# A two-layer gated cross-attention and expert block on eight cores: router logits from raw rows, paired chunks, another order of work

## The chip, the cores and the metric

One Trainium2 chip, eight cores, one program on each, with no exchange between them. The metric is the device time of the slowest core in microseconds, from one launch. The names of the engines here: PE is the tensor engine, DVE the vector engine, ACT the scalar engine, POOL the general one, SP the one that issues most transfers.

## What is computed

`x` is 4 x 512 rows of 128. The context has 4 x 32 rows. Two layers follow one another, each an attention over the context and an expert network, each added through the tangent hyperbolic of a gate. The masks, biases and shapes are left out here.

```python
x = x + tanh(g_xattn[0]) * attention0(layernorm(x), ctx)       # 16 heads of 8
x = x + tanh(g_ffn[0])   * ffn0(layernorm(x))
x = x + tanh(g_xattn[1]) * attention1(ctx, layernorm(x))       # queries from x
x = x + tanh(g_ffn[1])   * ffn1(layernorm(x))

# ffn0: 8 experts, each takes the 2048 / 8 = 256 rows of all 2048 that are best for it
Sm = softmax(xf @ Wr + br);  G, idx = top_k(Sm.T, n_tok // 8)
y.at[idx].add(G * (silu(tokens @ W_up[group] + b_up) @ W_down + b_down))

# ffn1: 16 routed experts of width 64, each row takes 4 of them, and 2 shared ones
probs = softmax(xt @ router_w.T);  topk_p, topk_i = top_k(probs, 4)
shared + einsum(gelu(xt @ routed_up) * gate, routed_down)      # gate = 0 where not chosen
```

## The kernel before

Each core owns 256 rows. For the choice of rows in ffn0 it needs the router's probabilities of all 2048 rows, so it computes the whole of attention0 for all four batches (b = 0 to 3, its own first) and everything behind it for its own 256 rows only (two tiles of 128, j = 0 and 1).

The work of each engine is an order written out by hand in the dictionary `ORDER`, a list of steps `name:a:b`, and each engine runs its list strictly in turn. Semaphores tie the lists together. The eight banks of PSUM (`TP, PQ, SM0, SM1, ST0, ST1, PV, SU`) are handed from step to step: `may_fill` lets PE write a bank once its last content was read, `is_full` lets a reader start, `is_read` waits for the reader. The steps that matter here:

- front: `K`, `WQ`, `KW` (keys and query weights folded into one matrix, by PE, then copied as `KR` and `KW` by ACT and DVE), `WR` (the router's weights centred and multiplied with the output weights), `V` (values).
- for each batch b of layer one: `LS:0:b` statistics and `LA:0:b` normalisation on DVE, `RS:0:b` the deviation on ACT; `LN:0:b` transposes on PE and ACT copies to `XR` and `XT`; `SM:t:b` scores of tile t for the maxima (PE, L694 and L695; DVE reduces, L1076; banks SM0 and SM1 in turn); `NM`, `NT` the negated maxima to rows; `ST:0:b` scores and exponentials (L718, L721, L519); `PV:0:b` products with the values and sums (L755, L761); `WG` weighing on DVE; `O:0:b` output projection together with the router's logits (L775, L778).
- the choice of rows for ffn0 (`R0`, `RM`, `RP`, `PX`, `TT`, `PR`, `CM`, `RK`, `CS`, `FL`), beside ffn0's products `UP0` and `DN`, and `Z:0`, `Z:1`, the sum of the gated experts for the two own tiles.
- layer two, own rows only: `LN:2`, `SM:4`, `NT:1`, `ST:1`, `PV:1`, `O:1` (attention1), then `LN:3` and the router product `R1` (L902), the gates `GA` on DVE, turned to rows by `TG`; `UP1:c` (L920, Gelu L607) for nine chunks of 128 hidden units; `SG:c` spreads the gates over the chunk (L927), DVE multiplies (L1285); `DN1:c` (L942) accumulates into banks SM0 and SM1 on top of what `O:1` left there; `FA` and the output transfers.
- `M0:0:b` and `M1:0:0` turn the masks into rows on DVE (L1125). `M1` waits for `mask_in[2]`, the transfer of `mask1`. `WD` scales the second layer's down weights on ACT (L595) and waits for `dn1_in`.
- `ID:n:p` are p idle products on PE with zeros. The order has six of them, at the start.

SP issues the transfers in a fixed order: EARLY weights, the first mask, MASKING weights, X of batch 1, the transposed rows of batch 0, PROJECT weights, and so on; the last are `w_down` in three parts, then `mask1`, `wdn1`, `wup1`. ACT issues the gates and X of batch 0 at the start. An activation table is loaded on ACT whenever a step needs another set (L447); the first tanh and the switch behind it have loads of their own (L437, L440).

## Time and profile before

| | us |
|---|---|
| median of 3 runs | 127.05 (126.94 to 129.38) |
| the profiled execution | 128.96 |
| its span on the slowest core (5) | 127.2 |
| the spans of the eight cores | 123.5 to 127.2 |
| PE busy on core 5 | 110.9 (87%) |
| DVE, ACT, POOL busy | 78.3, 65.7, 10.8 |

The span runs from a core's first instruction to its last. A window of the profile gives the busy time of each engine, then the granted clock of PE as a share of the full one. The column of the granted clock is 1.00 from the start of the records on; a change is known only from the first one noted.

### The profile page before, as it was taken

The numbers are of one execution on the slowest core, as the hardware profiler recorded it, in microseconds if no ns is written. First come the engines' busy times: TensorE is split into PE (matmuls) and PEld (weight loads), VectorE is DVE, ScalarE is ACT, GpSimd is POOL, SyncE is SP. The second block draws the span as 40 slices with busy tenths as digits, with TensorE's granted clock in tenths as the row PEclk, the third lists the DMA queues.
The fourth block names the chain that finished last, engine by engine and source line by source line (L and its number), as shares of the span: only waits on it lengthen the run. The fifth ranks groups of instructions, "written<-read, shape, count | busy, mean of one in ns | idle before, by whom it ended". The sixth has DMA issues, their size and how long they took to land.

```text
span 127.2 us, 1812 instructions; the slowest of 8 cores (123.5 to 127.2 us)
## 1 busy us (share of the span) xinstructions
PE 110.9 (87%) x579; PEld 70.8 (56%) x579; DVE 78.3 (62%) x278; ACT 65.7 (52%) x137; POOL 10.8 (9%) x20
## 2 busy tenths in 40 slices
...
GB/s 39 201 288 224 324 321 298 185 114 268 128 0 0 0 3 0 0 5 0 0 0 3 5 0 0 0 0 0 0 0 5 0 0 3 0 0 0 5 0 41
DMA packets 7720, 7.82 MB, mean 61 GB/s; under 512 B 662, under 2 KB 6366, under 8 KB 7711
## 3 DMA queue, kind: packets, MB, share of 16 engines
...
HBM read 7.57 MB, written 0.13 MB: 61 GB/s over the span
## 4 chain that ended last, share of the span: by engine, by line
PE 78%; ACT 6%; DVE 5%; DMA 5%; issue 3%; ACTq 0%; DVEq 0%
PE bank L718 11%; PE bank L860 8%; PE bank L942 6%; PE bank L920 5%; DMA X<-in_x 5%; PE bank L694 5%; PE bank L755 4%; PE bank L695 4%; PE bank L848 4%; PE bank L778 3%; PE bank L761 3%; PE bank L775 3%; PE bank L721 3%; PE bank L927 2%; PE bank L671 2%
## 5 line engine op out<-in xcount | busy, mean ns | idle before, releaser
L718 PE MATMUL bank<-XT,KW 128*128 128x512 f32 x32 | 16.7, 605 | 0.0
L1076 DVE TENSOR_REDUCE mx<-bank 128x16 f32<-128x512 f32 x18 | 12.2, 689 | 5.5 <-PE bank L695 5.4
L519 ACT ACTIVATE PT<-bank 128x512 f32<-128x512 f32 x16 | 9.5, 595 | 5.7 <-PE bank L721 5.7
L694 PE MATMUL bank<-KR,XR 128*128 128x512 f32 x18 | 10.3, 590 | 2.3 <-ACT XR L468 1.6
L447 ACT ACT_TABLE_LOAD x9 | 11.5, 1283 | 0.2
L860 PE MATMUL bank<-wdn,MID 128*128 128x256 f32 (+1 forms) x48 | 11.5, 384 | 0.0
L920 PE MATMUL bank<-XT,wup 128*128 128x256 f32 x18 | 8.6, 608 | 1.6 <-ACT PT L607 1.6
L860 PEld LDWEIGHTS bank<-wdn,MID 128*128 128x128 f32 (+1 forms) x48 | 8.8, 190 | 1.6 <-issue 0.5
L607 ACT ACTIVATE PT<-bank 128x256 f32<-128x256 f32 x9 | 3.3, 383 | 11.2 <-PE bank L920 11.2
L1106 DVE TENSOR_TENSOR AT<-bank,AT 128x512 f32<-128x512 f32 (+1 forms) x6 | 3.3, 552 | 8.8 <-ACT AT L535 8.8
L1285 DVE TENSOR_TENSOR PT<-bank,PT 128x256 f32<-128x256 f32 x8 | 3.2, 422 | 8.9 <-PE bank L927 8.9
L505 ACT ACTIVATE shift<-bank 32x512 bf16<-32x512 bf16 (+1 forms) x6 | 2.9, 475 | 11.2 <-PE bank L704 11.2
L942 PE MATMUL bank<-wdn,PT 128*128 128x128 f32 x36 | 8.2, 392 | 0.0
L718 PEld LDWEIGHTS bank<-XT,KW 128*128 128x128 f32 x32 | 5.6, 189 | 4.5 <-ACT PT L519 3.0
L695 PE MATMUL bank<-W,shift 128*128 128x512 bf16 x18 | 8.1, 448 | 0.0
L942 PEld LDWEIGHTS bank<-wdn,PT 128*128 128x128 f32 x36 | 6.8, 281 | 1.3 <-issue 1.3
L405 POOL TENSOR_SCALAR XBT<-XBT,bo_col 128x512 f32<-128x512 f32 x4 | 6.4, 1590 | 11.5 <-DMA XBT<-in_x_t 11.5
L694 PEld LDWEIGHTS bank<-KR,XR 128*128 128x128 f32 x18 | 3.9, 215 | 5.8 <-ACT XR L468 2.0
L848 PE MATMUL bank<-XT,wup 128*128 128x256 f32 (+1 forms) x24 | 6.8, 387 | 0.0
L775 PE MATMUL bank<-W,XBT 128*128 128x136 f32 x32 | 6.4, 280 | 0.3 <-ACT PRW L577 0.3
L1169 DVE SCALAR_TENSOR_TENSOR beats<-PRW,P,W 128x256 bf16<-128x256 f32 x16 | 6.5, 475 | 0.0
L778 PE MATMUL bank<-W,AT 128*128 128x136 f32 x32 | 6.4, 282 | 0.1
...
## 6 DMA issues: line engine op xcount, KB each, us to landing
...
```

Source lines behind the costliest of these rows:

```text
L447: act.preload_act_table_set(name)
L519: act.activation(PT[:, b % 2, c, :], bank[k][:], ACT.Exp).then_inc(read_out[k], 1)
L694: pe.matmul(bank[k][:], rows, KR[:, at, :], start=True, stop=False)
L695: fill(k)(pe.matmul(bank[k][:], masks, w16("mask_rows"), start=False, stop=True))
L718: pe.matmul(bank[k][:], KW[:, b, r], XT[:, b % DEPTH, :], start=True, stop=False)
L775: pe.matmul(o, XBT[:, S * b + 128 * j:S * b + 128 * j + 128], w("ident", E0), start=True, stop=False)
L778: ins = pe.matmul(o, AT[:, b % 2, t], w("wo0", E0), start=False, stop=True)
L848: fill(k)(pe.matmul(bank[k][0:fn, 0:OWN], wup[:, g, f0:f0 + fn], XT1[:, 0, :], start=True, stop=True))
L860: ins = pe.matmul(bank[k][:, 2 * D * (g % 2):2 * D * (g % 2) + 2 * D], MID[0:rows_in, NF * g + f, 128 * j:128 * j + 128], wdn[0:rows_in, f ...
L920: fill(k)(pe.matmul(bank[k][:, 0:OWN], wup1[:, 128 * c:128 * c + 128], XT1[:, 2, :], start=True, stop=True))
L942: ins = pe.matmul(bank[MAX1[j]][:, 0:D], HG[:, c, 128 * j:128 * j + 128], wdn1[:, c, :], start=False, stop=last, skip_group_check=True)
L1076: dve.tensor_reduce(mx[:, at, :], bank[k][:].rearrange("p (h k) -> p h k", h=H), AX_X, ALU.max)\
```

## The change

1. **Router logits of layer two from raw rows.** `X2B`, the rows ahead of attention1, are transposed (step `XT:0:j`, PE and ACT). `O:1:j` then multiplies them with `[wr1, ident]` and the attention with `[wowr1, wo1]`, 144 columns wide: the first 16 are logits of the centred router, the other 128 the rows. `wowr1` and the centred `wr1` come from two new parts of `WR` (2 and 3); `wr1` now stands ahead of `ident` among the EARLY weights. The product `R1` on PE is gone. On DVE `R1` reads the logits from the bank of `O:1`; ACT's `R1` scales by the deviation inside the exponential and sums at the same time. The gates are divided by their sum after the choice of four.
2. **Paired chunks.** `UP1` and `SG` work on two chunks of 128 hidden units in one bank, with one Gelu of 512 columns and one product on DVE of 512. There are five `UP1` (the last is single) and four `SG`.
3. **Tanh of the gates** as 1 - 2 / (exp(2g) + 1): the exponential on ACT, the rest in step `TH` on DVE, and one table load less at the start.
4. **Transfers.** The host lays X out by partition, so a partition's four rows are one piece of 2 KB and not four of 512 bytes. SP waits for the EARLY weights before it issues X of batch 1 and all that follows. PROJECT goes ahead of the transposed rows of batch 0. The rest of SP's order is unchanged.
5. **Another order** in all four lists. On DVE `M1:0:0` comes right behind `V:0:0` of layer one (before: behind `M0:0:3`), and ACT's `WD` behind `LN:0:2`. On PE all `UP1` and `SG` but for one come ahead of `DN1`. `ID` no longer waits for later marks and stands only at the start, six products as before.

The lists are shown in part (the first and last lines).

```diff
+XW, XW1 = D + E0, D + R1
...
+IDLE_BANKS = (SU, SU, SU, SU, SU, SU, SU, SU, PV, PV, PV, PV, SU, SU, ST0, TP)
...
 ORDER = {
     "tensor": """
-        ID:0:6 K:0:0 WQ:0:0 WR:0:0 KW:0:0 LN:0:0 SM:0:0 SM:1:0 SM:2:0 SM:3:0 WR:1:0 V:0:0 NT:0:0 ST:0:0 LN:0:1
-        PV:0:0 SM:0:1 SM:1:1 LN:0:2 SM:2:1 SM:3:1 O:0:0 SM:0:2 SM:1:2 NT:0:1 ST:0:1 LN:0:3 PV:0:1 SM:2:2
-        LN:1:0 SM:3:2 PR:0:0 SM:0:3 UP0:0:0 UP0:1:0 SM:1:3 PR:1:0 SM:2:3 NT:0:2 UP0:2:0 SM:3:3 UP0:3:0 O:0:1
...
-        LN:2:1 SM:4:1 NT:1:0 ST:1:0 NT:1:1 ST:1:1 PV:1:0 PV:1:1 O:1:0 O:1:1 LN:3:0 LN:3:1 R1:0:0 R1:0:1
-        UP1:0:0 UP1:3:0 UP1:8:0 UP1:7:0 TG:0:0 DN1:8:0 UP1:2:0 SG:0:0 SG:3:0 UP1:1:0 UP1:6:0 SG:7:0 DN1:3:0
-        SG:2:0 DN1:0:0 SG:1:0 UP1:5:0 SG:6:0 DN1:2:0 UP1:4:0 SG:5:0 SG:4:0 DN1:1:0 DN1:6:0 DN1:5:0 DN1:4:0
-        DN1:7:0""",
...
+        ID:0:6 K:0:0 WR:0:0 WQ:0:0 KW:0:0 LN:0:0 V:0:0 SM:0:0 SM:1:0 LN:0:1 SM:2:0 SM:3:0 SM:0:1 SM:1:1 NT:0:0
+        ST:0:0 PV:0:0 SM:2:1 LN:0:2 WR:1:0 SM:3:1 WR:2:0 SM:0:2 O:0:0 NT:0:1 ST:0:1 LN:1:0 PV:0:1 SM:1:2
+        PR:0:0 SM:2:2 UP0:0:0 UP0:1:0 PR:1:0 LN:0:3 SM:3:2 UP0:2:0 UP0:3:0 SM:0:3 NT:0:2 O:0:1 ST:0:2 PR:2:0
...
+        V:1:0 LN:2:1 SM:4:1 NT:1:0 ST:1:0 NT:1:1 ST:1:1 XT:0:0 PV:1:0 WR:3:0 PV:1:1 O:1:0 O:1:1 LN:3:0 LN:3:1
+        UP1:0:0 UP1:1:0 TG:0:0 UP1:4:0 SG:0:0 SG:1:0 UP1:2:0 SG:2:0 UP1:3:0 DN1:8:0 SG:3:0 DN1:3:0 DN1:5:0
+        DN1:4:0 DN1:0:0 DN1:2:0 DN1:6:0 DN1:1:0 DN1:7:0""",
     "scalar": """
...
     "scalar": """
-        RS:0:0 KW:0:0 LN:0:0 NT:0:0 RS:0:1 ST:0:0 RS:0:2 LN:0:1 PV:0:0 LN:0:2 NT:0:1 RS:0:3 RS:1:0 ST:0:1
...
+        RS:0:0 KW:0:0 RS:0:1 LN:0:0 LN:0:1 NT:0:0 ST:0:0 RS:0:2 PV:0:0 LN:0:2 WD:0:0 NT:0:1 RS:1:0 ST:0:1
+        RS:0:3 LN:1:0 RE:0:0 PV:0:1 PR:0:0 UP0:0:0 UP0:1:0 LN:0:3 PR:1:0 UP0:2:0 NT:0:2 UP0:3:0 RS:1:1 ST:0:2
...
+        R1:0:0 R1:0:1 LN:3:0 LN:3:1 UP1:0:0 UP1:1:0 UP1:4:0 UP1:2:0 UP1:3:0""",
...
     "vector": """
-        LS:0:0 SC:0:0 M0:0:0 K:0:0 WQ:0:0 KH:0:0 LA:0:0 KW:0:0 C4:0:0 SM:0:0 SM:1:0 WR:0:0 SM:2:0 SM:3:0
-        WR:1:0 NM:0:0 LS:0:1 V:0:0 LA:0:1 LS:0:2 M0:0:2 M0:0:1 LA:0:2 SM:0:1 SM:1:1 WG:0:0 SM:2:1 SM:3:1
-        NM:0:1 LS:0:3 LS:1:0 LA:0:3 R0:0:0 LA:1:0 SM:0:2 RM:0:0 SM:1:2 M0:0:3 M1:0:0 RP:0:0 SM:2:2 SM:3:2
...
+        TH:0:0 M0:0:0 C4:0:0 SC:0:0 K:0:0 KH:0:0 WQ:0:0 LS:0:0 LS:0:1 LA:0:0 KW:0:0 LA:0:1 SM:0:0 SM:1:0
+        M0:0:1 SM:2:0 SM:3:0 WR:0:0 NM:0:0 V:0:0 M1:0:0 M0:0:2 SM:0:1 SM:1:1 LS:0:2 LA:0:2 SM:2:1 WR:1:0
+        WG:0:0 WR:2:0 SM:3:1 M0:0:3 NM:0:1 LS:1:0 SM:0:2 LS:0:3 LA:1:0 R0:0:0 RM:0:0 RP:0:0 LA:0:3 PG:0:0
+        SM:1:2 SM:2:2 PX:0:0 WG:0:1 SM:3:2 NM:0:2 CM:0:0 LS:1:1 SM:0:3 CM:1:0 R0:0:1 CM:2:0 SM:1:3 WG:0:2
...
+        NM:1:0 SM:4:1 NM:1:1 V:1:0 WR:3:0 WG:1:0 WG:1:1 LS:3:0 LS:3:1 R1:0:0 R1:0:1 LA:3:0 LA:3:1 GA:0:0
+        TG:0:0 SG:0:0 SG:1:0 SG:2:0 SG:3:0 FA:0:0 FA:1:0""",
...
+def hidden_chunks(pair):
+    return slice(2 * pair, min(2 * pair + 2, CH1))
...
             weights_part(MASKING)
-            sp.dma_start(X[:, TB:2 * TB, :], x_dram[:, TB:2 * TB, :]).then_inc(x_in[1], 16)
+
+            sp.wait_ge(w_in[EARLY], 16)
+            sp.dma_start(X[:, TB:2 * TB, :], x[:, TB:2 * TB, :]).then_inc(x_in[1], 16)
+            weights_part(PROJECT)
             raw_rows(0)
-            weights_part(PROJECT)
...
             act.dma_start(gate_in[:], gates).then_inc(gates_in, 16)
-            act.dma_start(X[:, 0:TB, :], x_dram[:, 0:TB, :]).then_inc(x_in[0], 16)
-            act.preload_act_table_set("exp_and_others")
+            act.dma_start(X[:, 0:TB, :], x[:, 0:TB, :]).then_inc(x_in[0], 16)
+            act.preload_act_table_set("natural_log_exp_and_others")
             act.wait_ge(gates_in, 16)
-            act.activation(g_tanh[:], gate_in[:], ACT.Tanh).then_inc(tanh_done, 1)
-            act.preload_act_table_set("natural_log_exp_and_others")
+            act.activation(g_tanh[:], gate_in[:], ACT.Exp, scale=2.0).then_inc(gate_exps, 1)
...
                 elif name == "R1":
                     tables("natural_log_exp_and_others")
-                    for j in range(OT):
-                        is_read(act, TURN1[j], "R1", j)
+                    act.wait_ge(lg1_done[b], 1)
+                    act.wait_ge(rstd_done[(3, b)], 1)
                     act.wait_ge(gate_const, 1)
-                    act.activation(p1[:, :, 0:R1], lg1[:], ACT.Exp).then_inc(e1_done, 1)
+                    t = column(3, b)
+                    act.activation(p1[:, b, 0:R1], lg1[:, b, :], ACT.Exp, scale=rstd[:, t:t + 1],
+                                   accum_out=s1[:, b:b + 1]).then_inc(e1_done, 1)
                 elif name == "UP1":
                     tables("gelu_and_others")
                     k = ST0 + a % 2
                     is_full(act, k, "UP1", a)
-                    act.activation(HG[:, a, :], bank[k][:, 0:OWN], ACT.Gelu).then_inc(read_out[k], 1)
+                    chunks = hidden_chunks(a)
+                    act.activation(HG[:, chunks, :].rearrange("p c s -> p (c s)"),
+                                   bank[k][:, 0:OWN * (chunks.stop - chunks.start)], ACT.Gelu).then_inc(read_out[k], 1)
...
+            def turn_second(j):
+
+                k = TURN1[j]
+                may_fill(pe, k, "XT", j)
+                is_read(pe, SCORE1[j], "Z", j)
+                fill(k)(pe.transpose(bank[k][:, 0:128], X2B[:, j, :], ident))
+
             def project1(j):
 
                 k = MAX1[j]
                 may_fill(pe, k, "O", 1, j)
-                is_read(pe, SCORE1[j], "Z", j)
+                is_read(pe, TURN1[j], "XT", j)
                 pe.wait_ge(wo1_done, 1)
-                pe.matmul(bank[k][:, 0:D], ident, X2B[:, j, :], start=True, stop=False)
+                is_read(pe, PQ, "WR", 3)
+                pe.matmul(bank[k][:, 0:XW1], X2T[:, 128 * j:128 * j + 128], w("wr1", D), start=True, stop=False)
                 is_read(pe, SUM1[j], "PV", 1, j)
-                fill(k)(pe.matmul(bank[k][:, 0:D], AT1[:, j, :], w("wo1"), start=False, stop=True))
...
                 k = ST0 + c % 2
                 may_fill(pe, k, "UP1", c)
-                fill(k)(pe.matmul(bank[k][:, 0:OWN], wup1[:, 128 * c:128 * c + 128], XT1[:, 2, :], start=True, stop=True))
+                chunks = hidden_chunks(c)
+                for n, f in enumerate(range(chunks.start, chunks.stop)):
+                    ins = pe.matmul(bank[k][:, OWN * n:OWN * n + OWN], wup1[:, 128 * f:128 * f + 128], XT1[:, 2, :],
+                                    start=True, stop=True)
...
             def logits1(j):
-                k = TURN1[j]
-                is_full(dve, k, "R1", j)
+                k = MAX1[j]
+                is_full(dve, k, "O", 1, j)
                 lg = bank[k][:, 0:R1]
                 link(dve.tensor_reduce(m1[:, j:j + 1], lg, AX_X, ALU.max))
-                dve.tensor_scalar(lg1[:, j, :], lg, m1[:, j:j + 1], None, ALU.subtract).then_inc(read_out[k], 1)
+                dve.tensor_scalar(lg1[:, j, :], lg, m1[:, j:j + 1], None, ALU.subtract).then_inc(lg1_done[j], 1)
 
             def gates1():
 
                 dve.wait_ge(gate_const, 1)
-                dve.wait_ge(e1_done, 1)
-                p = p1[:, :, 0:R1]
-                link(dve.tensor_reduce(s1[:], p, AX_X, ALU.add))
-                link(dve.reciprocal(r1[:], s1[:]))
-                link(dve.tensor_tensor(p, p, spread(r1[:], 2, R1), ALU.mult))
+                dve.wait_ge(e1_done, OT)
+                dve.reciprocal(r1[:], s1[:])
                 for j in range(OT):
                     ins = dve.max(top8[:, j, :], p1[:, j, 0:R1])
                 link(ins)
@@ -1267,11 +1295,11 @@
                 for j in range(OT):
                     ins = dve.match_replace(rest[:, j, :], take8[:, j, :], p1[:, j, :], 0.0)
                 link(ins)
-                link(dve.tensor_tensor(gate[:], p, rest[:, :, 0:R1], ALU.subtract))
-
-                link(dve.tensor_copy(g3[:, :, 0, :], gate[:]))
+                link(dve.tensor_tensor(taken[:], p1[:, :, 0:R1], rest[:, :, 0:R1], ALU.subtract))
+                dve.tensor_tensor(g3[:, :, 0, :], taken[:], spread(r1[:], 2, R1), ALU.mult)
+                link(dve.tensor_tensor(gate[:], taken[:], spread(r1[:], 2, R1), ALU.mult))
+                dve.tensor_tensor(g3[:, :, 1, :], gate[:], g3[:, :, 0, :], ALU.subtract)
                 link(dve.tensor_tensor(gres[:], gate[:], g3[:, :, 0, :], ALU.subtract))
-                link(dve.tensor_copy(g3[:, :, 1, :], gres[:]))
                 dve.tensor_tensor(g3[:, :, 2, :], gres[:], g3[:, :, 1, :], ALU.subtract).then_inc(g3_done, 1)
 
             def gates_to_rows():
...
-                dve.tensor_tensor(HG[:, c, :], bank[k][:, 0:OWN], HG[:, c, :], ALU.mult).then_inc(read_out[k], 1)
+                hidden = HG[:, 2 * c:2 * c + 2, :].rearrange("p c s -> p (c s)")
+                dve.tensor_tensor(hidden, bank[k][:], hidden, ALU.mult).then_inc(read_out[k], 1)
...
+                elif name == "TH":
+                    dve.wait_ge(gate_exps, 1)
+                    link(dve.tensor_scalar(g_tanh[:], g_tanh[:], 1.0, None, ALU.add))
+                    link(dve.reciprocal(g_tanh[:], g_tanh[:]))
+                    dve.tensor_scalar(g_tanh[:], g_tanh[:], -2.0, 1.0, ALU.mult, ALU.add).then_inc(tanh_done, 1)
...
-        given["x"] = x_blocks[blocks].reshape(B * S, D)
-        given["x_t"] = given["x"].T
+        rows = x_blocks[blocks].reshape(B * S, D)
+        given["x"] = rows.reshape(NT, 128, D).transpose(1, 0, 2)
+        given["x_t"] = rows.T
```

## Rows read from the trace of the kernel before

**Rows 1.** the table of the cores: span, mean granted clock

```profile
core 3: 123.5 us, clock 0.959
...
core 5: 127.2 us, clock 0.933
```

**Rows 2.** busy us (count) by engine, granted clock, DMA share, GB/s; windows of core 5

```profile
20.00:28.00 8.00, 8.00 (x42) 4.59 (x45) 7.42 (x31) 4.48 (x11) 5.21 (x5) 1.00 0.76 187
28.00:36.00 8.00, 8.00 (x49) 4.72 (x42) 6.76 (x28) 3.89 (x9) 0.00 (x0) 1.00 0.51 166
...
60.00:80.00 20.00, 19.54 (x122) 13.72 (x121) 14.28 (x56) 15.18 (x29) 1.05 (x1) 1.00 0.00 1
...
91.00:104.40 13.40, 9.65 (x91) 6.83 (x90) 6.85 (x25) 6.57 (x23) 0.00 (x0) 1.00 0.01 1
...
107.00:113.00 6.00, 5.92 (x17) 3.66 (x18) 1.98 (x8) 1.46 (x5) 0.00 (x0) 0.50 0.00 0
```

**Rows 3.** the page, busy time, and a group of part 5

```profile
PE 110.9 (87%) x579; PEld 70.8 (56%) x579; DVE 78.3 (62%) x278; ACT 65.7 (52%) x137; POOL 10.8 (9%) x20
...
L447 ACT ACT_TABLE_LOAD x9 | 11.5, 1283 | 0.2
```

**Rows 4.** all records of L942 (DN1), core 5; ns minimum, median, maximum

```profile
L942 PE MATMUL bank<-wdn,PT x36: 274/421/582, 109.4 to 124.3; 128*128 128x128 f32 x36
```

**Rows 5.** the same line on core 3

```profile
L942 PE MATMUL bank<-wdn,PT x36: 275/275/582, 110.2 to 120.7; 128*128 128x128 f32 x36
```

**Rows 6.** SyncE's issues by time, core 5: start, duration

```profile
21.75 4.94 SPq L382 DMA_DIRECT2D mask<-in_mask_t  x1
```

**Rows 7.** transfers by line, core 5: KB, us from issue to landing

```profile
mask<-in_mask_t SPq DMA_DIRECT2D x1, 32.0 KB, 9.6
```

**Rows 8.** SyncE's issues by time, core 3

```profile
25.71 3.74 SPq L382 DMA_DIRECT2D mask<-in_mask_t  x1
```

**Rows 9.** transfers by line, core 3

```profile
mask<-in_mask_t SPq DMA_DIRECT2D x1, 32.0 KB, 8.1
```

**Rows 10.** DVE's mask operations (L1125), core 5: ns minimum, median, maximum

```profile
L1125 DVE TENSOR_SCALAR shift<-mask x5: 278/418/419, 9.3 to 40.0; 32x512 bf16<-32x512 int32 x4, 32x256 bf16<-32x256 int32 x1
```

**Rows 11.** operations by time, core 5: start us, duration us

```profile
9.37 0.30 ACT L459 ACTIVATE log_var<-mv,eps 128x4 f32<-128x4 f32 x1 [2.82 <-DVE mv L1035]
9.70 0.20 ACT L460 ACTIVATE rstd<-log_var 128x4 f32<-128x4 f32 x1
...
21.23 0.86 DVE L1032 BATCH_NORM_STATS2 stats<-X 128x6 f32<-128x128 f32 x4
...
22.13 0.38 DVE L1035 BATCH_NORM_AGGREGATE mv<-stats 128x2 f32<-128x6 f32 x4
...
23.11 0.69 DVE L1117 TENSOR_TENSOR VB<-VB,W 128x512 f32<-128x512 f32 x1
...
27.48 1.11 DVE L1056 TENSOR_SCALAR XN<-X,mv,rstd 128x128 f32<-128x128 f32 x4 [0.38 <-issue]
...
29.62 1.29 DVE L1076 TENSOR_REDUCE mx<-bank 128x16 f32<-128x512 f32 x2 [1.03 <-PE bank L695]
```

**Rows 12.** the chain that ended last, by time, core 5

```profile
28.92 0.43 PE bank L694
...
30.04 0.44 PE bank L671 x4
...
91.07 0.24 PE bank L896 x2
```

**Rows 13.** windows of core 1

```profile
92.20:95.60 3.40, 1.81 (x9) 0.83 (x7) 2.64 (x10) 1.90 (x9) 0.00 (x0) 1.00 0.00 0
96.00:99.00 3.00, 3.00 (x17) 2.65 (x17) 1.04 (x3) 0.27 (x1) 0.00 (x0) 0.50 0.02 5
```

**Rows 14.** operations by time, core 5

```profile
81.43 1.24 ACT L595 ACTIVATE wdn<-wdn,g_tanh 128x1152 f32<-128x1152 f32 x1
...
107.08 2.08 PE L920 MATMUL bank<-XT,wup 128*128 128x256 f32 x4 [1.57 <-ACT PT L607]
```

More of the change, by code:

```diff
@@ L296, in may_fill, with may_idle @@
                 eng.wait_ge(read_out[k], uses[k][key])
+        def may_idle(eng, k, n):
+            if held[n] > 0:
+                eng.wait_ge(read_out[k], held[n])
         def is_full(eng, k, *key):
@@ L331, in build @@
         gated_done = [sem(f"gated_done{t}") for t in range(OT)]
-        e1_done, g3_done, scaled_dn1 = sem("e1_done"), sem("g3_done"), sem("scaled_dn1")
+        lg1_done, e1_done, g3_done, scaled_dn1 = [sem(f"lg1_done{j}") for j in range(OT)], sem("e1_done"), sem("g3_done"), sem("scaled_dn1")
         ffn_done, y_done, y_out = [sem(f"ffn_done{j}") for j in range(OT)], [sem(f"y_done{j}") for j in range(OT)], sem("y_out")
@@ L585, in _ @@
                         .then_inc(read_out[TP], 1)
+                elif name == "XT":
+                    is_full(act, TURN1[b], "XT", b)
+                    act.activation(X2T[:, 128 * b:128 * b + 128], bank[TURN1[b]][:, 0:128], ACT.Copy)\
+                        .then_inc(read_out[TURN1[b]], 1)
                 elif name == "UP0":
@@ L643, in router_weights @@
                 may_fill(pe, PQ, "WR", part)
[L644 removed]
+                layer, experts, router = part // 2, (E0, R1)[part // 2], w(f"wr{part // 2}")
+                if part % 2 == 0:
                     pe.wait_ge(centre_done, 1)
[L646 removed]
+                    fill(PQ)(pe.matmul(bank[PQ][:, 0:experts], centre[:], router, start=True, stop=True))
                     return
[L648 to L650 removed]
+                pe.wait_ge(w_in[LAYER1 if layer else PROJECT], 16)
+                is_read(pe, PQ, "WR", part - 1)
+                fill(PQ)(pe.matmul(bank[PQ][:, 0:experts], w(f"wo{layer}t"), router, start=True, stop=True))
             def values(layer):
@@ L926, in spread_gate @@
                 is_read(pe, TP, "TG")
-                fill(k)(pe.matmul(bank[k][:, 0:OWN], w16("gate_rows")[0:3 * R1, 128 * c:128 * c + 128],
-                                  gT[0:3 * R1, :], start=True, stop=True))
+                for n, f in enumerate((2 * c, 2 * c + 1)):
+                    ins = pe.matmul(bank[k][:, OWN * n:OWN * n + OWN], w16("gate_rows")[0:3 * R1, 128 * f:128 * f + 128],
+                                    gT[0:3 * R1, :], start=True, stop=True)
+                fill(k)(ins)
             def down1(c):
@@ L941, in down1 @@
                         pe.wait_ge(xn_done[(3, j)], 1)
-                    ins = pe.matmul(bank[MAX1[j]][:, 0:D], HG[:, c, 128 * j:128 * j + 128], wdn1[:, c, :],
+                    ins = pe.matmul(bank[MAX1[j]][:, R1:XW1], HG[:, c, 128 * j:128 * j + 128], wdn1[:, c, :],
                                     start=False, stop=last, skip_group_check=True)
```

111 lines of the change are left out of this document (47 added, 64 removed).

## Prediction

> **What bounds the kernel now.** I began with the table of the cores: core 5 is the slowest at 127.2 us and core 3 needs 123.5 [rows 1]. Then the windows of core 5: from 20 us on TensorE (PE) has no idle time to speak of, 8.00 of 8.00 us in both windows between 20 and 36 and 19.54 of 20.00 between 60 and 80 [rows 2]. The page has the same over the whole span, 110.9 us or 87% [rows 3]. So between 20 and 91 us the time is PE's work: whatever leaves PE idle there moves the end by as much, and an earlier operand brings nothing. Behind 91 us the second layer is a chain of small steps (9.65 of 13.40 us busy [rows 2]), and from UP1 on PE is full again, but at the low clock: 0.50 of the full one, the level of 1.2 GHz, in the window from 107 [rows 2].
>
> The tail also explains the spread of the cores. A DN1 record (L942) has a median of 421 ns on core 5 and 275 ns on core 3 [rows 4, 5]; core 5's clock came back only near the end, core 3's earlier (mean clocks 0.933 and 0.959 [rows 1]). The maximum over cores is therefore set by the core whose clock returns last.
>
> Last I read the transfers, because the new orders move two steps that wait for late ones. `mask1` is issued at 21.75 us and its issue alone lasts 4.94 [rows 6]; it lands 9.6 us after the issue's start [rows 7], at 31.35. `wdn1` stands behind it in the queue. On core 3 `mask1` is issued at 25.71 [rows 8] and lands 8.1 later [rows 9], at 33.8.
>
> **The step that decides: M1 on VectorE (DVE).** M1:0:0 stood behind M0:0:3, at 40 us [rows 10], long after its transfer. Now it stands right behind V:0:0 of the first layer, and SP still issues `mask1` behind all of `w_down`. DVE is in order. In the old trace V's two operations end at 23.80 (23.11 + 0.69 [rows 11]), and the new order puts fewer things in front of them, so DVE is at M1 by 24 at the latest, I estimate 22, and stands until `mask1` lands at T. Queued behind it: M0:0:2, SM:0:1, SM:1:1, LS:0:2, LA:0:2. PE waits for these: SM:2:1 needs bank SM0 read by SM:0:1, and LN:0:2 needs the rows of LA:0:2.
>
> What T is: the bytes ahead of `mask1` are unchanged. X goes in packets of 2 KB for 512 bytes, and SP pauses until the EARLY weights are in. I found no row that says more than a microsecond or so for either; I take T = 30.8 on core 5 (31.35 less 0.55) and keep 28.5 and 32.5 as its ends.
>
> From T on: M1 0.28, M0:0:2 0.42 [rows 10], SM:0:1 and SM:1:1 1.29, LS:0:2 0.86 + 0.38 with 0.04 between them, then the deviations on ScalarE, 0.10 to start, 0.30 + 0.20 and small gaps, 0.65, LA:0:2 1.11 [rows 11]. Sum 5.03; PE's last transposition ends 0.15 later, at T + 5.2 = 36.0. PE then has done the old work up to LN:0:2, and SM:2:1 (0.45) beside it. In the old chain LN:0:2 started at 30.04 and took 0.44, so that work was done at 30.5, with SM:2:1 and without WR:1:0 (some 0.2) at 30.7 [rows 12]. Loss: 36.0 - 30.7 = **5.3 us**. PE is idle from the end of PV:0:0 (28.92 before, where the product behind it starts [rows 12], and earlier now) to 36.0 but for about 0.9 us. All that the front gains (X0 with fewer transfers beside it in the queues; one table load of ScalarE less; V, SM:0:1 and SM:1:1 ahead of PV) ends in this wait and counts nothing. Without the stall it would be worth 1 to 2 us.
>
> Right behind it DVE is what PE waits for, with WR:1:0, WG:0:0, WR:2:0 and NM:0:1 in line: some **0.5 us**, the extra product of WR:2:0 included (ends 0.2 and 1.0).
>
> **The clock in the stall.** On core 1 PE was busy 1.81 of 3.40 us (92.2 to 95.6), and the stretch from 96 to 99 shows 0.50 [rows 13]. The stall is emptier and longer, so I expect the clock to fall there, and PE to come back from it at the low level for several us, at half speed. The low stretch on core 1 lasted about 3 us; twice that is possible. Cost 1.7 us of lost work for 3.4 us low (ends 0 and 3.4): **1.7 us**.
>
> The Trainium skill ("DMA: Bandwidth & Descriptors", section "Queues, rings and completion order") says that each DMA engine takes descriptors in ring order, but that completion is not first-in first-out for the issuing engine. By the first half `mask1` stays behind `w_down` and the sum is as above; by the second it could land out of turn, which is the second rival. The traced landing agrees with the first half.
>
> **The middle.** WD:0:0 scales `wdn1` for 1.24 us [rows 14] on ScalarE behind LN:0:2. Without the M1 stall it would itself wait for its transfer, the last but one in the queue, and hold NT:0:1; now it lies in the time in which NM:0:1 is awaited, so 0, and up to 3 us if that cover went. Two table loads less on ScalarE (the table now changes seven times behind the start, nine before [rows 3]) and O:0:3 no longer right behind PV:0:3 can give back no more than PE's idle time: 0.46 of 20 us [rows 2]. **-0.6**, ends 0 and -1.
>
> **Second layer.** R1's product and its wait go. XT:0:0 and XT:0:1 (transposition and copy, like LN's) and WR:3:0 lie in the holes of a stretch in which PE idles 3.75 us. O:1 takes 144 columns for 128 and two more of DVE's operations (R1) now stand between the statistics and LA:3: +0.6 on the way to UP1, against -0.6 for the two products of R1 and an earlier LN:2:0. Zero, ends -0.5 and +0.7.
>
> From UP1 on: the table for Gelu is loaded behind R1's exponentials; these now run while LN:3 is on its way, so PE's wait of 1.57 us for the first Gelu [rows 14] goes nearly whole: **-1.5**. The gates lose one reduction and one product on DVE and start a microsecond sooner, with PE work in front of TG in both kernels: nothing. The pairs halve the number of evictions, not PE's columns: nothing of its own. What they and the order change is the mix: the nine UP1 chunks come first, all DN1 last. A dense beginning should bring the clock back sooner than on core 5. The prize is bounded by the cores: 127.2 - 123.5 = 3.7 us [rows 1]. I take 2.2 of it off the slowest core, since other cores then become the slowest (ends 0 and 3.7): **-2.2**.
>
> **Sum on core 5:** 5.3 + 0.5 + 1.7 - 0.6 - 1.5 - 2.2 = +3.2 us. Span 127.2 to 130.4. Core 3, with T 2.5 us later and a span of 123.5 to begin with [rows 1], comes out near it. This execution took 128.96 us with its slowest span at 127.2; the median of the runs is 127.05. Put on the median: **130.2 us**, 2.5% slower. About 2% (2.5 us) is what a measurement of this kernel can tell from no change.
>
> **Rivals.**
> 1. *The stall costs what was said, but the tail gives more, or the clock holds in the stall.* For it: 3.7 us of the tail are the clock's alone, and the clock's fall was only read from another stretch. Against: the low window on core 1 needed less idle time. 5.3 + 0.5 + 0 - 0.6 - 1.5 - 3.1 = +0.6: 127.7 us. Chance 0.30.
> 2. *The other side: `mask1` is there in time and the kernel is faster.* One mechanism: 2 KB packets for X and the new order of the queue bring T forward. It decides at T = 25.5, where T + 5.2 is 30.7; every us of T above that is one us. With T there the front's lead of 1 to 2 us stays and the clock holds: -1.4 - 0.6 - 1.5 - 2.2 = -5.7: 121.4 us. For it: the landing is bound by the queue, not by its 32 KB. Against: `w_down` goes ahead of it in both and nothing of that changes. Chance 0.16.
> 3. *The change does less than it says in the tail:* UP1's pairs wait for the 512-wide Gelu, DN1 stays at the low clock, and the slowest core is one with the late T of core 3, 2.5 us behind core 5's. From that core's span: 123.5 [rows 1] + 7.8 + 1.0 + 3.4 - 0.6 - 1.5 = 133.6, on the median 133.4 us. Chance 0.14.
>
> Forecast 0.40. The forecast's own range is 128.5 to 131.8.
>
> **Range and chances.** Case 1 and 3 bound the range: 125.5 to 133.5; outside lie most of case 2 and little of 3. Slower by over 2% (above 129.6): two thirds of the forecast, 0.27, nearly all of case 3, 0.13, and 0.06 of case 1: 0.46. Faster by over 2% (below 124.5): 0.13 of case 2 and 0.05 of case 1: 0.18. Within: 0.36.
>
> **What the new profile would show.** M1's operation starts at 29 to 34 us on every core, just as `mask1` lands, and DVE's idle time before it is 6 us or more, put down to a DMA. PE is idle 6 us or more between 27 and 37, and ST:0:1 starts near 40 us. Z:1 ends about 7 us later than at 91.3 [rows 12]. The granted clock has a 0.50 stretch near 34 to 40. No idle time stands before the third UP1 product, and the last DN1 records are near 275 ns on more cores. I am wrong if DVE gets through M1 before 26 us, if PE's idle time there is below 3 us, or if the tail from the first UP1 to the last DN1 takes under 14 us on every core.

## The result and the profile after

The changed kernel takes 134.46 us (median, 133.91 to 134.69), the kernel before 127.69 beside it: ratio 1.054, 95% interval 1.046 to 1.063, so it is slower. Its profiled execution took 134.69 us with a slowest span of 132.8 on core 4. Ratios here rest on the executions in the undisturbed state alone and medians on all of them, so the two can differ a little; for four kernels below (before_m1, m1_wd_back, mask1_early, late_nohold_oldx) too few were undisturbed for a ratio, and there the marks by stage, each the median over the eight cores of one profiled execution, carry the reading.

The table of the cores (span, mean granted clock), two of eight:

```profile
core 4: 132.8 us, clock 0.934
...
core 7: 128.0 us, clock 0.907
```

The page of the changed kernel, core 4: busy time by engine, granted clock over 40 slices, then groups of part 5 (busy us, mean ns | idle time before them, releaser):

```profile
PE 108.4 (82%) x581; PEld 70.0 (53%) x581; DVE 76.9 (58%) x278; ACT 61.6 (46%) x135; POOL 10.7 (8%) x20
...
PEclk9999999999555599999999999999999999985999
...
L714 PE MATMUL bank<-KR,XR 128*128 128x512 f32 x18 | 9.9, 557 | 10.6 <-DVE mx L1107 10.2
...
L1156 DVE TENSOR_SCALAR shift<-mask 32x512 bf16<-32x512 int32 (+1 forms) x5 | 1.9, 390 | 15.5 <-DMA mask<-in_mask_t 15.4
L458 ACT ACT_TABLE_LOAD x7 | 9.0, 1283 | 0.1
```

PE does 2.5 us less work than in [rows 3] and is busy 82% for 87%: the time grew by waiting. Two lines say where. 15.4 us of VectorE's idle time end with a mask transfer, and 10.2 us of TensorE's with VectorE's maximum. By time, on core 4 (start us, duration us, idle time before in brackets):

```profile
17.69 9.69 SPq L392 DMA_DIRECT2D wdn<-in_w_down  x3
27.43 3.44 SPq L394 DMA_DIRECT2D mask<-in_mask_t  x1
...
21.50 0.69 DVE L1148 TENSOR_TENSOR VB<-VB,W 128x512 f32<-128x512 f32 x1
36.53 0.62 DVE L1156 TENSOR_SCALAR shift<-mask 32x256 bf16<-32x256 int32 x2 [14.34 <-DMA mask<-in_mask_t]
37.18 1.29 DVE L1107 TENSOR_REDUCE mx<-bank 128x16 f32<-128x512 f32 x2
...
37.93 0.79 PE L714 MATMUL bank<-KR,XR 128*128 128x512 f32 x1 [9.43 <-DVE mx L1107]
```

M1 (the 32x256 operation) stands right behind V and is held 14.34 us. The mask's transfer is issued 5.7 us later than on core 5 before [rows 6]: the three issues of `w_down` ahead of it start 1.0 us later and last 9.69 us, where they lasted 5.03. TensorE's next product, SM:2:1, comes 9.43 us after the one before it. The rest of the stall is in the chain (start us, duration us), with the end of the span:

```profile
40.94 1.15 PE bank L691 x4
...
118.35 3.31 PE bank L935 x8
...
126.50 3.56 PE bank L961 x30
130.09 0.52 DVE Y L1412 x2
```

LN:0:2 (L691) ends at 42.09, where the prediction had 30.7 in the old trace [rows 12] and 36.0 in the new one. The windows of core 4, columns as in [rows 2]:

```profile
28.00:37.00 9.00, 0.50 (x2) 0.00 (x0) 0.47 (x2) 0.00 (x0) 2.50 (x2) 0.80 0.80 218
37.00:42.00 5.00, 2.31 (x8) 1.36 (x8) 4.24 (x16) 1.71 (x4) 0.00 (x0) 0.50 0.07 27
42.00:48.00 6.00, 6.00 (x29) 5.03 (x28) 3.25 (x11) 2.23 (x3) 0.00 (x0) 0.57 0.01 3
48.00:60.00 12.00, 12.00 (x60) 6.29 (x57) 9.02 (x38) 8.94 (x19) 0.00 (x0) 1.00 0.00 1
```

PE is busy 0.50 of 9.00 us; its clock falls to the low level (0.50, 1.2 GHz) at 33.5 us, in the middle of the wait, and stays there for 13.7 us, the last 5 of them with no idle time at all. The end goes the other way. All records of DN1 (L961), ns minimum, median, maximum:

```profile
L961 PE MATMUL bank<-wdn,PT x36: 272/275/377, 125.6 to 130.0; 128*128 128x128 f32 x36
```

Here the slowest core has the median of 275 ns; before, core 3 had it and core 5 did not [rows 4, 5]. The page of the kernel before, core 5, shows the low clock of its last stage as a row of fives:

```profile
PEclk9999999999999999999999999999999996555569
```

It stays low there for 17.1 us, on core 2 too, and for 10.2 us on the other six cores; in the changed kernel the stretch behind the first UP1 product lasts 3.4 us on all eight.

I read three marks by line on every core of each run: in Z:1 the moment at which the last product but one ends (the last one ends 0.2 to 0.3 us later in every kernel), called "Z:1 ends" below, the first product of UP1, and the end of the last copy to Y (medians, us; the differences are medians too):

| kernel | Z:1 ends | Z:1 to UP1 | UP1 to Y |
|---|---|---|---|
| before | 91.3 | 14.3 | 16.4 |
| after | 102.6 | 13.3 | 12.2 |
| before_m1 | 100.2 | 14.4 | 16.1 |
| m1_back | 92.9 | 13.3 | 12.3 |
| m1_wd_back | 92.9 | 13.3 | 12.3 |
| mask1_early | 93.7 | 13.3 | 12.2 |
| late | 90.8 | 13.3 | 12.3 |
| late_nohold | 91.2 | 13.4 | 12.7 |
| late_oldx | 89.9 | 13.3 | 12.7 |
| late_nohold_oldx | 90.3 | 13.3 | 12.3 |
| after_oldx | 101.7 | 13.3 | 12.3 |
| after_idle | 100.1 | 13.3 | 12.2 |
| late_gelu2 | 90.4 | 13.3 | 12.3 |
| late_idle | 90.1 | 13.3 | 10.7 |

So the change loses 11.3 us up to Z:1 and wins 5.2 behind it, on the median core. From the slowest core before (5) to the slowest after (4) it loses 14.0 us up to Z:1 (91.3 to 105.3 at the end of the last product) and wins 8.3 behind it, 8.2 of them from UP1 on (20.5 to 12.3).

The last column goes by the clock. These are the same tails, from UP1 to Y, on every core of all fourteen profiled executions, sorted by how long the low stretch at UP1 lasts:

| low stretch, us | order of before: tail, us (cores) | order of the change: tail, us (cores) |
|---|---|---|
| none | | 10.7 (17) |
| 3.4 | | 12.1 to 12.4 (59) |
| 6.8 | 15.0, 15.3 (2) | 13.1 to 13.3 (12) |
| 10.2 | 16.1 to 16.5 (12) | |
| 13.7 | | 16.5 to 16.7 (8) |
| 17.1 | 20.5, 20.6 (2) | |

Half speed costs half of the low time that lies in the tail (3.2 of the 3.4 us, 9 of the 10.2, all of the 17.1). Less that half, an estimate, the old order needs 11.8 to 12.0 us and the new one 10.2 to 10.7: some 1.2 us of the gain are the change's own work, and 2.9 on the median core and 6.9 on the slowest are the clock.

### The profile page after: what moved, and what is told of

It is laid out like the page before. It is cut to its first block, busy times and chain, and to the rows that moved or that the text cites. A ratio compares the mean times of both kernels' runs of the same rounds, so it can differ in the third digit from the quotient of the medians.

```text
span 132.8 us, 1814 instructions; the slowest of 8 cores (128.0 to 132.8 us)
## 1 busy us (share of the span) xinstructions
PE 108.4 (82%) x581; PEld 70.0 (53%) x581; DVE 76.9 (58%) x278; ACT 61.6 (46%) x135; POOL 10.7 (8%) x20
## 4 chain that ended last, share of the span: by engine, by line
PE 60%; ACT 4%; DVE 3%; issue 2%; DVEq 0%
PE bank L738 8%; PE bank L888 7%; PE bank L935 5%; PE bank L876 4%; PE bank L795 4%; PE bank L775 3%; PE bank L714 3%; PE bank L798 3%; PE bank L961 3%; PE bank L781 3%; PE bank L715 2%; PE bank L691 2%; PE bank L741 2%; PE bank L751 2%; ACT GO L562 2%
## 5 line engine op out<-in xcount | busy, mean ns | idle before, releaser
L714 PE MATMUL bank<-KR,XR 128*128 128x512 f32 x18 | 9.9, 557 | 10.6 <-DVE mx L1107 10.2
L470 ACT ACTIVATE log_var<-mv,eps 128x4 f32<-128x4 f32 (+1 forms) x12 | 3.6, 298 | 21.7 <-DVE mv L1066 21.5
L888 PE MATMUL bank<-wdn,MID 128*128 128x256 f32 (+1 forms) x48 | 11.3, 382 | 0.0
L1156 DVE TENSOR_SCALAR shift<-mask 32x512 bf16<-32x512 int32 (+1 forms) x5 | 1.9, 390 | 15.5 <-DMA mask<-in_mask_t 15.4
L691 PE MATMUL bank<-W,XN 128*128 128x128 f32 x22 | 5.1, 340 | 5.5 <-DVE XN L1087 5.4
L516 ACT ACTIVATE shift<-bank 32x512 bf16<-32x512 bf16 (+1 forms) x6 | 2.9, 476 | 11.3 <-PE bank L724 11.3
L691 PEld LDWEIGHTS bank<-W,XN 128*128 128x128 f32 x22 | 3.3, 156 | 9.0 <-issue 8.5
L1063 DVE BATCH_NORM_STATS2 stats<-bank 128x6 f32<-128x128 f32 x20 | 5.0, 289 | 4.4 <-PE bank L798 4.2
L795 PE MATMUL bank<-W,XBT 128*128 128x136 f32 x32 | 7.3, 312 | 0.0
L798 PE MATMUL bank<-W,AT 128*128 128x136 f32 x32 | 7.0, 306 | 0.0
L775 PE MATMUL bank<-PT,VB 128*32 128x512 f32 (+1 forms) x48 | 7.0, 498 | 0.0
L935 PE MATMUL bank<-XT,wup 128*128 128x256 f32 x18 | 6.4, 496 | 0.6 <-ACT XT L493 0.6
## 6 DMA issues: line engine op xcount, KB each, us to landing
W<-in_weights SPq DMA_DIRECT2D x1, 614.5 KB, 11.9
```

The lines of the kernel that those rows point to most:

```text
L691: ins = pe.transpose(bank[k][:, 128 * j:128 * j + 128], rows, ident)
L714: pe.matmul(bank[k][:], rows, KR[:, at, :], start=True, stop=False)
L775: ins = pe.matmul(bank[kv][32 * c:32 * c + 32, 0:n], values, rows, start=True, stop=True, tile_position=(0, 32 * c))
L795: pe.matmul(o, XBT[:, S * b + 128 * j:S * b + 128 * j + 128], w("ident", E0), start=True, stop=False)
L798: ins = pe.matmul(o, AT[:, b % 2, t], w("wo0", E0), start=False, stop=True)
L888: ins = pe.matmul(bank[k][:, 2 * D * (g % 2):2 * D * (g % 2) + 2 * D], MID[0:rows_in, NF * g + f, 128 * j:128 * j + 128], wdn[0:rows_in, f ...
```

## Experiments

**M1 alone, in the kernel before (before_m1).**

```diff
-  ... LS:0:1 V:0:0 LA:0:1 ...   ... SM:1:2 M0:0:3 M1:0:0 RP:0:0 ...
+  ... LS:0:1 V:0:0 M1:0:0 LA:0:1 ...   ... SM:1:2 M0:0:3 RP:0:0 ...
```

> The kernel before with one step moved: VectorE's M1:0:0 goes from behind M0:0:3 to right behind V:0:0, as in the change. It waits there for the old transfer, which landed between 30.5 and 33.8 us on the eight cores (31.35 on core 5). Theory of the prediction: idle VectorE from about 24 to the landing, LN:0:2 about 5 to 6 us later than before, some 2 us of lost clock, 134 to 136 us. Rival (in the old order the stall is taken up by slack further down, at the end of the first layer): 128 to 131.

138.61 us beside 128.82 for the kernel before. VectorE's operations by time, core 5:

```profile
23.48 0.69 DVE L1117 TENSOR_TENSOR VB<-VB,W 128x512 f32<-128x512 f32 x1
36.02 0.28 DVE L1125 TENSOR_SCALAR shift<-mask 32x256 bf16<-32x256 int32 x1 [11.84 <-DMA mask<-in_mask_t]
```

One step of one engine's order costs 8.9 us at Z:1 and 9.8 in the time (10.2 between the quickest executions, 136.61 and 126.38), more than the whole change. The theory's direction holds; its 134 to 136 us was too low, for the core whose mask comes last (36.0 us here, where 31.35 was assumed) sets the time.

**M1 back, WD early (m1_back); both back (m1_wd_back).** In the changed kernel:

```diff
-  vector: V:0:0 M1:0:0 M0:0:2 ... SM:3:1 M0:0:3 NM:0:1
+  vector: V:0:0 M0:0:2 ... SM:3:1 M0:0:3 M1:0:0 NM:0:1
   m1_wd_back also:
-  scalar: LN:0:2 WD:0:0 NT:0:1 ... UP0:11:0 BD:0:0
+  scalar: LN:0:2 NT:0:1 ... UP0:11:0 WD:0:0 BD:0:0
```

> The changed kernel with one step moved: VectorE's M1:0:0 (layer two's mask to rows, which waits for the last mask transfer) goes back from right behind V:0:0 to right behind M0:0:3. ScalarE's WD:0:0 stays early, behind LN:0:2, where it waits for the second layer's down weights; in the changed kernel they land some 37.5 us into core 4's span, about 1 us behind the mask. Theory (the wait for the mask is first, WD's wait stands right behind it): VectorE's idle time of 10 to 14 us ahead of M1 goes, but ScalarE now stands 5 to 8 us at WD with NT:0:1 queued behind it, so the second block's scores ST:0:1 start near 40 instead of 48. 126 to 130 us, against 134.5. Rival 1 (WD's wait is hidden, all of the loss is M1's): 121 to 124. Rival 2 (the mask's wait only stands where something else of the change would have waited anyway, late X rows or weights): 132 to 135.

> As m1_back, and ScalarE's WD:0:0 also goes back to where it was before, behind UP0:11:0, so that neither step waits early for a late transfer. Theory: the whole loss of the first layer is these two steps; what is left is the shorter end of the second layer (some 6 us from the end of Z to the end of the span): 120 to 124 us, and 3 to 7 us below m1_back. Rival 1 (WD never mattered): equal to m1_back within 1 us. Rival 2 (the slower early transfers and SP's wait cost the first layer by themselves): 126 to 130.

m1_back took 127.57 us (ratio 1.007, 0.996 to 1.017), m1_wd_back 127.04 us, beside 128.82. The loss goes with M1. But WD's return brings nothing on top, at Z:1 92.9 us in both, against the expected 3 to 7. The rows by time of m1_back, core 4, show why: behind M0:0:3 the mask was still late in the new, shorter order, and WD's wait ran at the same time:

```profile
28.63 0.42 DVE L1156 TENSOR_SCALAR shift<-mask 32x512 bf16<-32x512 int32 x1
31.46 0.28 DVE L1156 TENSOR_SCALAR shift<-mask 32x256 bf16<-32x256 int32 x1 [2.41 <-DMA mask<-in_mask_t]
...
33.49 1.26 ACT L610 ACTIVATE wdn<-wdn,g_tanh 128x1152 f32<-128x1152 f32 x1 [5.39 <-DMA wdn<-in_w_dn]
```

In m1_wd_back M1's wait is still there (33.55 on core 4, 1.49 idle). With two waits side by side, taking one away showed nothing here.

**The transfer moved, not the step (mask1_early).**

```diff
             sp.dma_start(mask0[64:96, S:], mask_t0[:, S:]).then_inc(mask_in[1], 16)
+            sp.dma_start(mask1[64:96, :], mask_t1).then_inc(mask_in[2], 16)
 ...
-            sp.dma_start(mask1[64:96, :], mask_t1).then_inc(mask_in[2], 16)
```

> The changed kernel with every engine's order kept; SP issues layer two's mask right behind the second piece of the first layer's mask instead of behind the three w_down issues. Theory (what M1 waits for is only a transfer issued too late): the mask lands between 20 and 26 us, M1 waits 0 to 3 us instead of 10 to 14; WD still waits for the down weights near 37, so 126 to 130 us, as m1_back. Rival 1 (WD's wait is hidden): 121 to 124. Rival 2 (a small strided transfer is slow wherever it stands, and here it pushes X rows and the up weights back by its own 3 to 5 us of issue): 130 to 134.

126.87 us beside 128.82. M1 follows V without a wait, and WD's own wait is now bare. Operations by time, core 4:

```profile
21.46 0.69 DVE L1148 TENSOR_TENSOR VB<-VB,W 128x512 f32<-128x512 f32 x1
22.19 1.03 DVE L1156 TENSOR_SCALAR shift<-mask 32x256 bf16<-32x256 int32 x2
...
34.79 1.25 ACT L610 ACTIVATE wdn<-wdn,g_tanh 128x1152 f32<-128x1152 f32 x1 [3.95 <-DMA wdn<-in_w_dn]
```

The mask, issued early, lands at 10.5 to 16.6 us, well before the 20 to 26 expected; what M1 waited for was its place in the queue.

**Both waits gone (late).** WD:0:0 as in m1_wd_back, transfers as in the change, and M1:0:0 still later:

```diff
-  vector: V:0:0 M1:0:0 M0:0:2 ... CM:0:0 LS:1:1
+  vector: V:0:0 M0:0:2 ... CM:0:0 M1:0:0 LS:1:1
```

> The changed kernel with both early waits gone: VectorE's M1:0:0 goes behind CM:0:0 (some 10 to 12 us later than in m1_wd_back, where the mask, at 31 to 36 us, was still up to 3.5 us late for it behind M0:0:3), and ScalarE's WD:0:0 behind UP0:11:0. All transfers stay as in the change. Theory: Z:1 ends at 90 to 92 us on the median core (before 91.3, changed 102.6, m1_wd_back 92.9), the end behind it stays at 25.5: 1 to 2 us below m1_wd_back per core. Rival (M1's remaining wait was hidden behind late X rows): Z:1 at 92.9 again.

124.21 us beside 126.83, ratio 0.985 (0.974 to 0.996): the first arrangement whose interval lies below 1, though by less than the 2% that would settle it. Z:1 ends at 90.8, so the whole early part of the change, without the two steps, is worth 0.5 us at Z:1, no more than two runs of one front differ by. Against mask1_early's 93.7 it is 2.9 us: WD's bare wait, its own 1.25 us of work, and M1's 0.28 us ahead of the stage, which were not parted. Against the changed kernel's 102.6, M1 and WD together cost 11.8.

**What moved the landing (late_nohold, late_oldx, late_nohold_oldx, after_oldx).**

```diff
   nohold:
-            sp.wait_ge(w_in[EARLY], 16)
   oldx:
+        x_dram = x.rearrange("(t p) h -> p t h", p=128)
-  ... sp.dma_start(X[:, TB:2 * TB, :], x[:, TB:2 * TB, :])        (all four parts)
+  ... sp.dma_start(X[:, TB:2 * TB, :], x_dram[:, TB:2 * TB, :])
-        given["x"] = rows.reshape(NT, 128, D).transpose(1, 0, 2)
+        given["x"] = rows
```

> As late, without SP's wait for the first weights ahead of X's second part. It tells what moved the last mask's landing T from 31.4 us (median of the cores, before) to 33.9 (changed). If SP's wait did: SP issues everything some 1 to 2 us earlier and T falls to 31 to 32, with X's second part earlier too. If the layout of X did: T stays at 33 to 34. The time changes by less than 1.5 us against late either way, as T is off the path here.

> As late, but x stands in memory as rows again and is read in pieces of 512 bytes as before, with SP's wait kept. If X's new layout (pieces of 2 KB) slowed the early transfers: the first part of X lands sooner than the 9.0 us of the changed kernel's core 4 (8.0 before), T falls to 31 to 32.5, and the span by 0.5 to 2 us against late. If not: T at 33 to 34, and no change or a slightly later X.

> late_oldx without SP's wait for the first weights, the fourth corner beside late, late_nohold and late_oldx. Against late_oldx only SP's wait differs. If the wait does nothing with either layout: within 1 us of late_oldx (122.5), the mask at 31 to 32.5, Z:1 at 90. If holding X's second part back protects the first weights: K:0:0 and Z:1 0.5 to 1.5 us later. If it is a loss: Z:1 at 89.

> The changed kernel with x in memory as rows again, read in pieces of 512 bytes as before; every order, both early waits and SP's wait stay. It asks how much of the late mask is X's layout. Theory: the mask lands 1 to 2 us sooner (median core 32 instead of 33.9 us at M1's start) and the span follows one for one: 132 to 133.5 us, VectorE still idle 8 to 11 us ahead of M1. Rival 1 (the landing does not depend on X): 134 to 135. Rival 2 (the old layout removes most of the loss): below 130.

late_nohold took 125.15 us (ratio 0.986, 0.978 to 0.995), late_oldx 122.45 (0.953, 0.942 to 0.965), late_nohold_oldx 123.49 (before 128.53), after_oldx 133.34 (1.037, 1.018 to 1.056). SP's wait does nothing that can be seen. The old layout of X is 0.9 us better at Z:1 in all three pairs (90.8 to 89.9, 102.6 to 101.7, 91.2 to 90.3); late_gelu2 and late_idle, with the front of late_oldx, read 90.4 and 90.1, so the true gain may be half of that. M1's start moves by 0.6 us with it (33.9 to 33.3 on the median core, after and after_oldx), not by the 1 to 2 expected.

For the landing itself I took the end of the last packet of the mask's transfer on each core (M1 starts about 1 us behind it: 35.18 and 36.53 on core 4 of the changed kernel; the prediction's T is the later moment):

| transfers | landings | mean | earliest to latest |
|---|---|---|---|
| as before (before, before_m1) | 16 | 31.4 | 29.8 to 35.0 |
| as changed (after, m1_back, m1_wd_back, late, after_idle) | 40 | 32.8 | 30.5 to 36.0 |
| changed, old X (late_oldx, after_oldx, late_gelu2, late_idle) | 32 | 32.3 | 29.9 to 36.6 |
| changed, no wait (late_nohold) | 8 | 32.0 | 29.5 to 34.3 |
| changed, neither (late_nohold_oldx) | 8 | 32.6 | 31.2 to 35.7 |

With the new list of transfers the mask lands 1.4 us later on average, but that rests on two executions of the old list (means 30.8 and 32.0) against five of the new (32.1 to 33.1), so the size is rough; neither X's layout nor SP's wait accounts for it by itself. What is left of the change in the list (wider weights, PROJECT ahead of the first raw rows) was not tried alone, so the split stays open. The scatter is larger than the shift: in each profiled execution of a kernel with the changed list the latest of the eight cores has it between 33.4 and 36.0 us, and in before_m1, with the old list, at 35.0.

**The clock in the stall (after_idle).**

```diff
-  ST:0:0 PV:0:0 SM:2:1
+  ST:0:0 PV:0:0 ID:14:36 SM:2:1
```

> The changed kernel with 36 products of idle data added on TensorE right behind PV:0:0, where it stands idle from 28.5 to 37.9 us on core 4; at 0.22 us each they take 7.9 us and end before M1 does. They compute nothing and touch a free bank. It prices the clock that falls in the stall (13.65 us at 0.50 on core 4). Theory (low clock behind the stall is a cost of its own): the low stretch near 33 to 47 us shrinks or goes and the span falls by 1.5 to 4 us: 130.5 to 133. Rival 1 (what follows the stall is bound by VectorE and ScalarE, the clock costs nothing): 134 to 135. Rival 2 (the products outlast the stall, or the clock falls in them anyway): 135 to 139.

133.36 us, ratio 1.042 (1.028 to 1.056), Z:1 2.5 us earlier than in the changed kernel. The filler and the product behind it on core 3, by time, then a window of the same core:

```profile
28.66 7.94 PE L901 MATMUL bank<-idle 128*128 128x512 bf16 x36
36.26 0.58 PE L714 MATMUL bank<-KR,XR 128*128 128x512 f32 x1
```

```profile
37.00:42.00 5.00, 5.00 (x35) 3.80 (x33) 4.52 (x19) 3.18 (x5) 0.00 (x0) 1.00 0.00 0
```

On six cores the low stretch is gone; on cores 5 and 7 it comes back behind the filler, for 6.8 and 3.4 us (0.73 from 37 to 42 on core 5). The idle time that is left between SM:2:1 and LN:0:2 does not part the two groups (2.29 us on core 5, 1.61 on core 7, but 1.98 on core 6, which keeps the full clock), so what decides it stays open. M1 starts at 34.0 us on the median core, as in the changed kernel (33.9), so the 2.5 us are the clock's; the wait itself is the rest.

**The width of the Gelu (late_gelu2).**

```diff
-                    act.activation(HG[:, chunks, :].rearrange("p c s -> p (c s)"),
-                                   bank[k][:, 0:OWN * (chunks.stop - chunks.start)], ACT.Gelu).then_inc(read_out[k], 1)
+                    for n, f in enumerate(range(chunks.start, chunks.stop)):
+                        ins = act.activation(HG[:, f, :], bank[k][:, OWN * n:OWN * n + OWN], ACT.Gelu)
+                    ins.then_inc(read_out[k], 1)
```

> late_oldx (median 122.5 us, median 12.7 us from the first UP1 product to the last row of Y) with one part of the tail undone: ScalarE's Gelu of a pair of chunks is again one instruction for each chunk (two of 128x256, 0.38 us each, for one of 128x512 at 0.60 us), the pair's bank is freed after the second. Everything else of the pairing stays. If the wide Gelu carries the gain (the prediction gave it 1.5 us): 13.5 to 14.5 us in the tail and about 1 us more in the time. If the dense order of products and the shorter VectorE chain carry it: within 0.5 us of late_oldx.

122.69 us beside 128.53 (ratio 0.953, as late_oldx), 12.3 us in the tail: no loss. Core by core its tails are those of the wide Gelu at the same low stretch (10.7 without one, 12.1 to 12.4 with 3.4 us). The wide instruction brings nothing of its own; the 1.2 us that are not the clock's come from the order and the shorter gate chain, which were not taken apart further.

**Six products before the last stage (late_idle), on late_oldx.**

```diff
-  O:1:0 O:1:1 LN:3:0 LN:3:1
+  O:1:0 O:1:1 ID:8:6 LN:3:0 LN:3:1
```

> late_oldx with six products of idle data behind O:1:1, where TensorE waits 1.7 us and then 0.56 us for the second layer's norm just before its clock falls (0.50 for 3.4 to 13.7 us from about 102 on). They take 1.3 us. Theory (the fall follows from this idle stretch, and the low stretch costs the tail): the low stretch goes on most cores, 11 to 12 us from the first UP1 product on instead of 12.7 (and on the worst core 17 to 12), 119.5 to 122. Rival (the clock falls all the same, or the products delay LN:3:0): 122.5 to 124.

119.24 us (118.44 to 119.86) beside 128.53, ratio 0.934 (0.923 to 0.945), where late_oldx had 0.953: it beats both kernels by more than the change lost. Core 5 of late_oldx by time, then the same stretch of late_idle:

```profile
101.70 0.71 PE L692 MATMUL bank<-W,XN 128*128 128x128 f32 x2 [1.70 <-DVE XN L1088]
102.97 3.75 PE L936 MATMUL bank<-XT,wup 128*128 128x256 f32 x8 [0.56 <-ACT XT L494]
...
109.11 2.07 PE L936 MATMUL bank<-XT,wup 128*128 128x256 f32 x4
```

```profile
100.52 1.46 PE L902 MATMUL bank<-idle 128*128 128x512 bf16 x6
102.38 0.62 PE L692 MATMUL bank<-W,XN 128*128 128x128 f32 x2 [0.40 <-DVE XN L1088]
103.56 1.97 PE L936 MATMUL bank<-XT,wup 128*128 128x256 f32 x8 [0.56 <-ACT XT L494]
...
106.85 1.13 PE L936 MATMUL bank<-XT,wup 128*128 128x256 f32 x4
```

The idle products fill what was waiting anyway; the eight products of UP1 take 1.97 us for 3.75, four take 1.13 for 2.07. From the first UP1 product to Y it is 10.7 us for 12.7 on the median core, and for 16.6 on core 5, which was the one core of that execution with a low stretch of 13.7 us. No core of late_idle shows a low stretch between 102 us and the last product of DN1; seven of late_oldx's do, for 3.4 to 13.7 us.

## Why the prediction was wrong, by its own steps

The direction, the deciding step and its mechanism were right, and the time was not: 134.46 us lies 1 us above the range and 4.3 above the forecast. Two terms were too small and of opposite sign. On the slowest core the front lost 14.0 us for the 6.9 of the sum (5.3 + 0.5 + 1.7 - 0.6), and the tail gave back 8.2 for 3.7; that the miss is no larger is luck.

- **T, the landing of the mask: this is the term that failed.** "I found no row that says more than a microsecond or so for either; I take T = 30.8 on core 5." M1 started at 36.5 us on the core that set the time and at 33.9 on the median core. Two things were missed. The new list lands the mask later on average, by 1.4 us as far as the few executions tell. And once the path runs through a landing, the slowest core is the one whose landing is last: the spread of some 5 us over cores and executions then belongs in the sum. The profile had it (33.8 on core 3, from [rows 8, 9]); I used it only for the third rival. The 5.7 us between 30.8 and 36.5 are most of the 7.1 by which the front's sum was short.
- **M1 to LN:0:2, 5.2 us:** 5.56 on core 4 (36.53 to 42.09), part of it at the low clock. Right. With the late T the loss at LN:0:2 is 11.4 us for 5.3 (42.09 less 30.7).
- **Backlog +0.5 and clock +1.7:** the clock fell for 13.7 us on core 4 instead of 3.4, but from 33.5 on, 3 us ahead of M1, so part of it fell into the wait; after_idle puts its price at 2.5 us on the median core, inside the range of 0 to 3.4.
- **Middle -0.6, WD at 0 and "up to 3 us if that cover went":** the cover held as long as M1's stall stood; bare, WD costs up to 2.9. From the end of LN:0:2 (before: the prediction's 30.7) to the start of the last product of Z:1, core 5 before takes 60.4 us (30.7 to 91.1) and core 4 of late, at full clock, 60.7 (29.25 to 90.0): the -0.6 did not come.
- **Second layer up to UP1, 0:** right for the core that it was made for (13.1 us on core 5 before, 13.1 on core 4 after, from the end of the last product of Z:1). The median gains 1.0 (14.3 to 13.3), since four cores before (1, 4, 6, 7) had a low stretch of 3.4 us at about 95 us [rows 13] and none has one there after.
- **UP1 on, -1.5 and -2.2: the second term that failed.** The -4.2 of the median core (16.4 to 12.2) looks like the -3.7, but the sum was made for the slowest core, and there it was -8.2 (20.5 to 12.3). The part that is not the clock's was 1.2 for 1.5 (estimate, see the table of tails). The clock's part was 6.9 for 2.2: I had bounded it by the distance to core 3, 3.7 us, but core 3 itself was low for 10.2 us. The tail was under 14 us on every core, one of the signs I had named as proof against me.
- **M1 at 29 to 34 us on every core:** four of eight lie above (34.55 to 36.53). PE's idle time, VectorE's idle time and its cause, the low clock and the table loads came as said; ST:0:1 started at 48.1 on core 4, not near 40.
- **Rivals.** The second (mask in time, 121.4) did not occur in the change itself. mask1_early has the mask in time with every order kept and took 126.87 us (124.64 at the quickest), since WD's wait, put at nothing, was bare there; with that gone too, late and its variants took 122.5 to 125.2. The third came nearest in number, 133.4, with the right cause, a late T on the slowest core (33.3 in its sum, 36.5 measured), and a wrong tail.
- **Ring order.** The mask landed with its place in the queue, at 10.5 to 16.6 us issued early and at 29.5 to 36.6 issued behind `w_down`. The first half of the rule cited from the Trainium skill ("DMA: Bandwidth & Descriptors", section "Queues, rings and completion order"), that each DMA engine takes descriptors in ring order, agrees with these landings; the second half, on the order of completion, no run here tests.

Together, at the median core: 9.3 us for the wait for the mask, with the early WD in it (after_idle's 100.1 less late's 90.8), 2.5 for the clock, -0.5 for the rest of the front, make +11.3; what is behind Z:1 gives 5.2 back.
